# One rotation product of VectorE moved behind two splits of the attention's output

### Which function is being tuned?

```python
q = jnp.einsum('blh,ph->blp', hidden_states, Wq).reshape(B, L, NUM_HEADS, HEAD_DIM).transpose(0, 2, 1, 3)
k = jnp.einsum('blh,ph->blp', hidden_states, Wk).reshape(B, L, NUM_HEADS, HEAD_DIM).transpose(0, 2, 1, 3)
v = jnp.einsum('blh,ph->blp', hidden_states, Wv).reshape(B, L, NUM_HEADS, HEAD_DIM).transpose(0, 2, 1, 3)
q, k = apply_rope(q, k, pos, pos)          # q * cos + rotate_half(q) * sin, and k likewise
s = jnp.einsum('bhqd,bhkd->bhqk', qb, kb) * scale
a = jax.nn.softmax(jnp.where(qi >= ki, s, -jnp.inf), axis=-1)
outs.append(jnp.einsum('bhqk,bhkd->bhqd', a, vb))
...
return jnp.einsum('blp,hp->blh', out, Wo) + bo
```

### Which lines change?

`rotate` is cut in two. `rotate_first` has the waits and the first two operations; `rotate_last` has the third, which signals `qk_products`. In the loop's body, the last rotation of the group (queries, second half) now has its third operation behind the two `tail_o` of the next group's first half. Everywhere else both parts follow each other as before.

```diff
-            def rotate(j, half, pair):
+            def rotate_first(j, half, pair):
...
                 nc.vector.tensor_tensor(into[:, 1, 0], src[:, 1], over(neg, BH), ALU.mult)
 
-                nc.vector.tensor_tensor(into[:, 1, 1], src[:, 0], over(sin, BH), ALU.mult)\
+            def rotate_last(pair):
+                sin = rot[3 * pair + 1]
+                nc.vector.tensor_tensor(prods[:, pair, 1, TH:2 * TH].rearrange("p (b t) -> p b t", b=BH),
+                                        ps_qk[:, 2 * pair, :].rearrange("p (b t) -> p b t", b=BH), over(sin, BH), ALU.mult)\
                     .then_inc(qk_products, 1)
+
+            def rotate(j, half, pair):
+                rotate_first(j, half, pair)
+                rotate_last(pair)
...
                 rotate(g + 2, 1, 0)
-                rotate(g + 2, 1, 1)
+
+                rotate_first(g + 2, 1, 1)
                 tail_o(g + 1, 0)
                 tail_o(g + 1, 1)
+                rotate_last(1)
```

More of the change, by code:

```diff
@@ L1031, in rotate @@
                     dve.wait_ge(qk_rotated, j * 4 + (n - 1))
-                cos, sin, neg = rot[3 * pair:3 * pair + 3]
+                cos, _, neg = rot[3 * pair:3 * pair + 3]
                 src = ps_qk[:, 2 * pair:2 * pair + 2, :].rearrange("p a (b t) -> p a b t", b=BH)
```

### What did one profiled run look like?

One profiled execution on the slowest core, in us unless ns is written; L12 is line 12 of the kernel. 1 busy time (PEld: TensorE's weight loads), 2 busy tenths in 40 slices (PEclk: granted clock), 3 DMA queues, 4 the chain that ended last, 5 costly groups with the idle time before them and its releaser, 6 DMA issues.

```text
span 387.4 us, 18843 instructions
## 1 busy us (share of the span) xinstructions
PE 366.0 (94%) x8005; PEld 266.4 (69%) x8005; DVE 311.8 (80%) x749; ACT 247.8 (64%) x513; POOL 230.4 (59%) x179
## 2 busy tenths in 40 slices
PE   7899998999999999999999999999999899999995
PEld 3788888864765655665665665665666589888884
DVE  2677777778989969878788698698678997988886
ACT  4468888766796586586585684783877554433442
POOL 9245777757967369769769679589999500000000
PEclk9999999999999999999999999999999999999999
DMA  7491000030011101201102102001100000000000
GB/s 270 177 394 67 0 0 0 0 108 2 3 56 30 29 0 45 63 0 54 54 0 63 45 0 81 27 0 27 27 4 2 3 3 2 2 28 27 0 27 27
DMA packets 6133, 16.91 MB, mean 44 GB/s; under 512 B 992, under 2 KB 2528, under 8 KB 5728
## 3 DMA queue, kind: packets, MB, share of 16 engines
q1 hardware_dynamic: 5696, 16.45, 12.3%
q10 hardware_dynamic: 416, 0.16, 0.2%
HBM read 15.57 MB, written 1.05 MB: 43 GB/s over the span
## 4 chain that ended last, share of the span: by engine, by line
PE 36%; POOL 26%; issue 18%; DVE 14%; ACT 4%; POOLq 0%; DVEq 0%; ACTq 0%
POOL arena L1356 11%; POOL w_hi L1363 5%; PE ps_s L437 5%; PE ps_o L437 4%; PE ps_s L419 3%; PE ps_s L421 3%; PE ps_qk L419 3%; PE ps_s L420 3%; PE ps_qk L421 3%; PE ps_qk L420 3%; POOL raw_qk L1365 2%; POOL w_lo L1367 2%; PE ps_s L430 2%; PE ps_o L430 2%; POOL raw_o L1365 2%
## 5 line engine op out<-in xcount | busy, mean ns | idle before, releaser
L1356 POOL TENSOR_TENSOR arena<-arena 128x1024 f32<-128x1024 f32 x32 | 75.6, 2366 | 42.4 <-DVE arena L1039 42.3
L826 ACT COPY k_bd<-arena 32x1024 f32<-32x1024 f32 x64 | 66.8, 1044 | 5.9 <-POOL arena L1356 4.9
L1035 DVE TENSOR_TENSOR arena<-ps_qk,tab 128x1024 f32<-128x1024 f32 x32 | 38.9, 1216 | 26.1 <-PE ps_qk L421 26.0
L850 ACT COPY p_bd<-turned 32x512 f32<-32x512 f32 x64 | 39.4, 616 | 22.8 <-DVE turned L1068 21.7
L419 PE MATMUL ps_qk<-hs_hi,w_lo 128*128 128x512 f16 (+2 forms) x132 | 48.9, 374 | 0.4 <-DVE hs_lo L1126 0.3
L421 PE MATMUL ps_qk<-hs_hi,w_hi 128*128 128x512 f16 (+2 forms) x132 | 48.9, 373 | 0.0
L420 PE MATMUL ps_qk<-hs_lo,w_hi 128*128 128x512 f16 (+2 forms) x132 | 48.9, 373 | 0.0
L419 PE MATMUL ps_o<-w_hi,hs_lo 128*128 128x256 f16 x128 | 34.9, 273 | 0.7 <-ACT v_s L843 0.7
L419 PE MATMUL ps_s<-o_hi,w_lo 128*128 (+1 forms) x128 | 34.9, 273 | 0.3 <-DVE arena L1249 0.3
L420 PE MATMUL ps_s<-o_lo,w_hi 128*128 (+1 forms) x128 | 34.9, 273 | 0.0
L421 PE MATMUL ps_s<-o_hi,w_hi 128*128 (+1 forms) x128 | 34.9, 273 | 0.0
(11 more groups left out here) (179 smaller groups left out, 1028.6 us busy)
## 6 DMA issues: line engine op xcount, KB each, us to landing
raw_qk<-w_qk_dram SPq DMA_DIRECT2D x6, 512.0 KB, 3.4
arena<-w_first_dram SPq DMA_DIRECT2D x1, 2520.0 KB, 9.3
arena<-w_first_dram SPq DMA_DIRECT2D x1, 2100.0 KB, 13.9
raw_v<-w_v_dram SPq DMA_DIRECT2D x7, 256.0 KB, 2.6
raw_o<-w_o_dram SPq DMA_DIRECT2D x7, 256.0 KB, 2.6
w_gru<-w_conv_dram SPq DMA_DIRECT2D x1, 1024.0 KB, 4.7
xT<-x_t_dram SPq DMA_DIRECT2D x1, 896.0 KB, 8.7
w_gru<-w_ih_dram SPq DMA_DIRECT2D x1, 768.0 KB, 4.5
```

The source lines that it names most:

```text
L826: last = nc.scalar.copy(k_bd[rows, :, half * BH:(half + 1) * BH, h, :], k_s[rows, :, half * BH:(half + 1) * BH, :])
L850: last = nc.scalar.copy(p_bd[part, half, :, STEPS * (b % 2):STEPS * (b % 2 + 1)], turned[part, half, :, :])
L1035: nc.vector.tensor_tensor(into[:, 0].rearrange("p a b t -> p (a b) t"), src.rearrange("p a b t -> p (a b) t"), over(cos, 2 * BH), ALU.mult)
L1356: nc.gpsimd.tensor_tensor(into, both[:, 0], both[:, 1], ALU.add).then_inc(qk_rotated, 1)
```

### How fast was the old version?

| what | value |
|---|---|
| time, median of 3 runs | 389.77 us (389.55 to 390.05) |
| profiled execution, its own time | 389.5 us |
| its span | 387.4 us |
| PE busy | 366.0 us, 94% |
| DVE busy | 311.8 us, 80% |
| ACT busy | 247.8 us, 64% |
| POOL busy | 230.4 us, 59% |
| granted TensorE clock | 1.0 of full speed |
| chain of waits, by engine | PE 36%, POOL 26%, issue 18%, DVE 14%, ACT 4% |

### Faster or slower?

Change in run time: +0.65%.

| what | before | after |
|---|---|---|
| time, median of 5 runs | 390.05 us (389.55 to 390.33) | 392.42 us (392.07 to 393.38) |
| ratio after to before | | 1.0065, 95% interval 1.0049 to 1.0081 |
| span of the profiled execution | 387.4 us | 391.6 us |
| PE busy | 366.0 us | 367.2 us |
| POOL idle ahead of its additions, until VectorE's last product | 42.3 us | 44.5 us |

The account below looks back on a forecast made before the run. TensorE was taken to set the loop's pace, with GpSimd's delay carried through at its end. Holds of 1.1 us plus 1.37 us of lateness sum to 2.5 us, so 389.77 becomes 392.2 us, between 391.0 and 393.0.

Parts of the forecast that it names:

- the two terms of the cost: TensorE's holds for the weights in four groups, 1.1 us, plus the product's delay reaching the last scores, 1.37 us.
- A rival: Set against the theory in the experiments: the 2.4 us cost spreads evenly over six groups, 0.4 us each; no chance given.
- The gain of TensorE: Second half's attention in each group: VectorE's lower halves end about 0.45 us earlier, and TensorE gains that.
- The hold for the weights: TensorE's key and query projection: the later GpSimd split holds it 0.27 us per group, four groups, 1.1 us.
- The full lateness at the loop's end: GpSimd gets no rest after the last delayed split, so the full 1.37 us reaches the last scores and all behind.
- The sign: Loop's last additions: GpSimd's row names no idle time ahead, and ScalarE waits 1.29 us for the first of them.
- The other side: Weights' slack larger than read, four 0.45 us gains stand, loop's end absorbs GpSimd's delay: 388.0 us; faster by over 0.2%: 0.05.

### Why was the prediction right?

Forecast were 392.2 us, between 391.0 and 393.0, with slower at 0.85. Measured were 392.42 us, 0.65% above the kernel before. The mechanism held, with two sizes off: the two terms of the cost were forecast as 1.1 + 1.37 us, and came to 0.91 + 1.34 us.

**Main cause.** The kernel became slower because the moved product is the signal that starts GpSimd's chain, and at the end of the attention loop GpSimd has no idle time to take up the delay. On VectorE the last rotation product now starts 3.19 us behind the group's first attention instead of 1.84 us. GpSimd adds it, splits the next weights and goes on. At the end of the loop GpSimd works without a break up to the keys of the last scores, so the 1.35 us of lateness reaches them whole. With the new order in the fifth of the loop's six groups alone, the stretch from the start of TensorE's attention loop to the start of its last scores took 1.34 us longer, of the 2.26 us that it took longer with the change whole. A rival, that every group pays the same, would have given 0.4 us.

**The gain of TensorE, forecast 0.45 us per group,** from the earlier lower halves that its second attention waits for. Measured 0.45 us: its second attention begins 3.32 us after the first instead of 3.77. It was real, and was lost again at TensorE's next wait for GpSimd.

**The hold for the weights, forecast 0.27 us in four groups, 1.1 us in all:** TensorE's projection of keys and queries would wait for GpSimd's later split of their weights. The split ended 1.33 us later, not 1.37, and a group took 28.10 us instead of 27.87, 0.23 us more. With the new order in all groups but the fifth the stretch took 0.91 us longer. The mechanism was right and the size about 0.2 us too large. GpSimd's split had 1.1 us in hand before. It was made 1.3 us late, while TensorE arrived 0.4 us early: such a hold is one lateness minus the slack, and what TensorE gained in front of it doesn't count.

**The full lateness at the loop's end, forecast 1.37 us.** Measured 1.34 us. The sign was in the kernel before: its loop's last two additions had no idle time ahead, and ScalarE waited 1.29 us for the first of them. That wait alone says too much: TensorE's last scores were held by only 0.2 us of it. With GpSimd's work on the convolution's weights moved away from there, the kernel before reached them just 0.2 us sooner. But nothing was left to take up more. In an earlier group GpSimd has two waits among its four additions, of 2.2 and 3.3 us; the first of them takes up the lateness and shrinks to 1.1 us. With GpSimd's 7.1 us of work on the convolution's weights moved away, the difference between the two orders at the last scores fell from 2.26 to 0.66 us. That shows that the backlog, not the late product alone, makes the cost at this place. As a remedy the move failed: it held the convolution, and in whole time the two orders then stood 3.6 us apart, both slower than their originals.

**The other side, forecast as 388.0 us** with TensorE's gains kept, if the weights' slack were larger and the backlog were absorbed. Neither was so: TensorE waited for the split in five groups, 2.9 us in all (the fifth of these waits is hidden behind the backlog), and ScalarE's wait grew to 2.42 us.

The Trainium skill, "Perfetto Trace Analysis", section "Optimization Strategy", says to look for the gaps on the engine that sets the pace and for the instruction whose signal ends each. This case agrees with it. The gap of 0.86 us ahead of the second attention was found and halved. Another signal to the same engine, GpSimd's, which had ended no gap there before, became the one that came last.

### What carries over to other kernels?

When an operation is moved back on one engine, list everything that its signal starts, and follow each up to where the engine concerned next has idle time. A wait of 2.2 us in a loop's steady part took up a lateness of 1.1 us every time. Look at the last round separately: extra work put there (7.1 us here, against 5.5 us of waits) may have used that idle time up, and then the same lateness is paid once in full. A gain on the busiest engine counts only up to its next wait for an engine that the change has delayed.

### What was not expected of the hardware?

**The clock.** With GpSimd's two operations on the convolution's weights moved behind the last output weights, in the new order, TensorE was idle for 2.5 us ahead of the last output's projection and 2.4 us behind it, and its granted clock fell. The windows of this run (busy times of PE, PEld, DVE, ACT and POOL, then the granted clock):

```profile
305.00:312.00 7.00, 6.13 (x21) 2.48 (x22) 5.52 (x9) 1.52 (x3) 6.88 (x3) 0.76 0.00 1
...
317.00:330.00 13.00, 12.95 (x292) 12.04 (x293) 10.37 (x18) 7.14 (x12) 0.00 (x0) 0.87 0.01 3
```

A mean of 0.76 in a stretch of 7 us is a mix of the two levels. The weight loads of the projection tell them apart, in the timeline:

```profile
306.30 0.10 PEld L419 LDWEIGHTS ps_qk<-o_hi,w_lo 128*128 128x128 f16 x1
306.52 0.10 PEld L420 LDWEIGHTS ps_qk<-o_lo,w_hi 128*128 128x128 f16 x1
...
307.73 0.15 PEld L421 LDWEIGHTS ps_qk<-o_hi,w_hi 128*128 128x128 f16 x1 [0.28 <-issue]
308.15 0.15 PEld L419 LDWEIGHTS ps_qk<-o_hi,w_lo 128*128 128x128 f16 x1 [0.28 <-issue]
```

They follow each other by 0.22 us at first and by 0.43 us from 307.3 us on, twice the distance: 2.4 and then 1.2 GHz. TensorE had been idle for 2.5 us and busy for 1.4 us when the distance doubled. From 310.6 us, after eight matmuls, it is 0.22 us again. As an estimate from these distances, that cost 8 x 0.21 = 1.7 us. The Trainium skill, "TensorE: Matmul & The Clock Gate", section "Wait — 56ns, not 53.3ns?", states 215.7 ns warm and 426.7 ns cold from one matmul of 512 columns to the next, and the trace agrees. In the kernel before, whose TensorE waited 1.1 us and 0.2 us at these two places, the granted clock stayed at 1.00 from 300 to 345 us. In the same stretch it was 0.92 in this run, and 0.96 with the same move in the old order, where TensorE waited 1.1 and 3.2 us. So an experiment that moves a wait on TensorE can also be charged for the clock.

**VectorE beside GpSimd.** Lower halves of the convolution's input, 0.67 us each when GpSimd is idle, took 1.34 and 3.48 us in the run with the move in the old order and 3.96 us in the one with the new order, while GpSimd spread the convolution's weights. Both their inputs lie in the on-chip memory SBUF. Each time such an operation ended 0.54 us after one of GpSimd's copies: 308.11 after 307.57, 312.11 after 311.57, 315.71 after 315.17. In the same way VectorE's own spreading copy took 1.22 us in these two runs and 3.47 us in the kernel before, where it ended 1.09 us after GpSimd's second copy. So these VectorE operations seem to have waited for GpSimd's running instruction to end, while their time counts as busy. It is read from the ends alone; no run here was made to test it.
